# Two graph attention layers on one core: small matmul groups placed side by side on TensorE, and both PSUM banks of a group evicted by one ScalarE instruction

## The chip, the cores and the metric

The kernel runs on one core of a Trainium2 chip. The metric is the device time of one execution in microseconds (us), as the median of several runs. PE is TensorE, ACT ScalarE, DVE VectorE, POOL GpSimd, SP the engine that issues the DMAs.

## What is computed

128 graphs of 64 nodes with 384 features pass two attention layers, each with a residual and a normalisation over the features (cut from the reference; `jnp` throughout):

```
x = layernorm(x + L0(x, adj));  x = layernorm(x + L1(x, adj))
# L0: 6 heads of 64
q, k, v = x @ Wq + bq, x @ Wk + bk, x @ Wv + bv
probs = softmax(q @ k.T / 8 + where(adj, 0, -9e15));  L0 = (probs @ v) @ Wf + bf
# L1: 12 heads of 32
h = x @ W;  th = tanh(h);  attn = th @ w_src + (th @ w_dst).T
attn = softmax(where(adj, leaky_relu(attn, 0.2), -999))
feat = elu(attn @ h + b);  gate = sigmoid(x @ H_w.T + H_b)
L1 = gate * feat + (1 - gate) * x
```

## The kernel before, in words

The 8192 tokens are cut into 32 chunks of 256 (four graphs). The work is a software pipeline that is written out by hand: `steps` (L249) calls, for each engine, a function `step(T, par, on)` for T = 0 to 35, and `on(k)` says whether chunk T - k exists. A step does the projections and scores of chunk T, the first attention's values and normalisation of chunk T - 1, the second layer's products of T - 2, its softmax and values of T - 3, and the last normalisation of T - 4. Steps 6 and up run in a loop of two steps each, so every second step ends with a branch. Within a step each engine works strictly in the order in which its function is written; all ordering between engines is by semaphores, and `wait` and `wait_apart` turn a chunk number into a count. `wait_apart` also waits for several semaphores at once.

PE's list in a step (L749 to L868) is, with the names used below: q and k products, three groups (L715 to L717, three matmuls for each piece, since both sides are split into a high and a low part); between the first and the second the four logits matmuls (L765); the **x1 transposes** (L731, 12 matmuls of 64x64); the **v** products, 18 of 384 columns; **t0**, the transposes of the first attention's probabilities s0 (L787, 12); **s0**, the scores (L796, 48); **pv0**, probabilities times v (L810, 48); the **h** products, 18; the transposes of z and of h (L731, 12 each); the **wf** products, 18; the **terms** (L841); the **gate** products in three groups of 9, with **t1**, the transposes of the second attention's probabilities a1 (L731, 12 for each half of the tokens), behind the first and the second group; **pv1**, probabilities times h (L868, 96).

PSUM is four pairs of two banks. A transpose group writes both banks of a pair, and ACT then evicts it: p0T (L528), x1h and x1T (L515, L518), thT (L552), el (L493), p1T (L573), each by two instructions, one a bank. res (L557), the output, is read by ACT from the pair that holds z transposed, after POOL's chain of five small operations (L407 to L436) has made rstd and shift. On DVE the step begins with the elu of chunk T - 4 (L604), which waits for ACT's el and exp, goes on to gated (L612) and z (L616), then the leaky, mask and row maximum of both halves of the second softmax (L625 to L630), the first softmax (L641, L645), cl (L650), the row sum and the reciprocals of the second softmax (L653, L656) and the first normalisation (L596 to L689). POOL subtracts the row maxima, multiplies by reciprocals (L429, L439) and makes the low parts xl and x1l.

Of the kernel before, what the change touches and what calls it, by code (L numbers as in the profile page):

```python
# [6 lines left out]
def graph_attention_pair(nc, x_tok, x_feat, adj_heads, adj_nodes, wq, bq, wk, bk, wv, bv, wf, bf,  # L7
# [48 lines left out]
    with ctx:  # L56
# [157 lines left out]

        def upto(T, k, per, n):
            return T * per + (n - k * per)
# [153 lines left out]
        def _(pool):  # L370
# [26 lines left out]
            def input_low(T, par, on, k):  # L397
                i = (par + k) % 2
                wait(pool, s_xh, T, on, k, 1, 1)
                wait(pool, s_v, T, on, k + 2, 2, 2)  # L400
                pool.tensor_tensor(xl[i][:, :, :], xt[i][:, :, :], xh[i][:, :, :].bitcast(F32),  # L401
                                   ALU.subtract).then_inc(s_xl, 1)

            def inverse_std(T, on, k, s_moments, s_eps, s_done, n, eps):

                wait(pool, s_moments, T, on, k, 2, 2)
                pool.tensor_tensor(ve[n][:, :], mv[n][:, :, 1], eps, ALU.add).then_inc(s_eps, 1)  # L407
                wait(pool, s_eps, T, on, k, 1, 1)
                pool.tensor_tensor(rstd[n][:, :], ve[n][:, :], power[:, :], ALU.pow).then_inc(s_done, 1)  # L409

            def step(T, par, on):
                if on(3):
                    wait(pool, s_max1, T, on, 3, 2, 1)
                    pool.tensor_tensor(a1_part(0), a1_part(0), stat1(0, 0), ALU.subtract).then_inc(s_sub1, 1)  # L414
                if on(2):
                    wait(pool, s_x1t_sb, T, on, 2, 2, 2)
                    wait(pool, s_gate, T, on, 3, 3, 3)
                    pool.tensor_tensor(x1l[:, :, :], x1T[par][:, :, :], x1h[:, :, :].bitcast(F32), ALU.subtract).then_inc(s_x1l, 1)  # L418
                if on(3):
                    wait(pool, s_max1, T, on, 3, 2, 2)  # L420
                    pool.tensor_tensor(a1_part(1), a1_part(1), stat1(0, 1), ALU.subtract).then_inc(s_sub1, 1)  # L421
                if on(-1):
                    input_low(T, par, on, -1)
# [3 lines left out]
                if on(3):  # L427
                    wait(pool, s_rec1, T, on, 3, 2, 2)
                    pool.tensor_tensor(a1_part(1), a1_part(1), stat1(2, 1), ALU.mult).then_inc(s_p1b, 1)  # L429
                if on(4):  # L430
                    inverse_std(T, on, 4, s_mv2, s_ve2, s_rstd2, 1, eps_last[:, :])
                    wait(pool, s_rstd2, T, on, 4, 1, 1)
                    wait(pool, s_res, T, on, 5, 2, 2)
                    pool.tensor_tensor(ve[1][:, :], mv[1][:, :, 0], rstd[1][:, :], ALU.mult).then_inc(s_mean2, 1)
                    wait(pool, s_mean2, T, on, 4, 1, 1)
                    pool.tensor_tensor(shift[:, :], zero[:, :], ve[1][:, :], ALU.subtract).then_inc(s_shift2, 1)  # L436
# [3 lines left out]
                if on(1):  # L440
                    inverse_std(T, on, 1, s_mv, s_ve, s_rstd, 0, eps_first[:, :])
# [8 lines left out]
            input_low(-1, 1, lambda k: k == -1, -1)  # L450
# [3 lines left out]
        def _(act):  # L454
# [10 lines left out]
            def input_high(T, par, on, k):  # L465
                i = (par + k) % 2
                wait_dma(act, s_x_in, T, par, on, k)
                wait(act, s_v, T, on, k + 2, 2, 2)
                act.activation(xh[i][:, :, :], xt[i][:, :, :], ACT.Copy).then_inc(s_xh, 1)  # L469

            def exp1(T, on, part):
                wait(act, s_sub1, T, on, 3, 2, part + 1)
                act.activation(a1_part(part), a1_part(part), ACT.Exp).then_inc(s_exp1, 1)  # L473

            def leaky(T, on):

                if on(3):
                    for part in range(2):
                        wait(act, s_logit, T, on, 3, 2, part + 1)
                        wait(act, s_t1, T, on, 4, 2, 2)  # L480
                        act.activation(a1_half(part), logits(part), ACT.Copy, scale=ALPHA).then_inc(s_slope, 1)

            input_high(-1, 1, lambda k: k == -1, -1)
# [4 lines left out]
            def step(T, par, on):  # L488
                if on(4):
                    for g in range(G):  # L490
                        wait(act, s_pv1, T, on, 4, 1, 1)
                        wait(act, s_u1, T, on, 5, 2, 2)
                        act.activation(tokens_of(el, g), six(bank[2 + g]), ACT.Relu,  # L493
                                       bias=b1_neg[:, :], scale=-1.0).then_inc(s_neg, 1)
                    wait(act, s_neg, T, on, 4, 2, 2)
                    act.activation(el[:, :, :], el[:, :, :], ACT.Exp, scale=-1.0).then_inc(s_el, 1)  # L496
                if on(0):
                    for m in range(KT):
                        wait(act, s_qk, T, on, 0, 3, m + 1)
                        wait(act, s_s0, T, on, 1, 1, 1)  # L500
# [28 lines left out]
                if on(3):  # L529
                    exp1(T, on, 0)  # L530
# [373 lines left out]
```

## Time and profile before

| | before |
|---|---|
| median of 3 runs | 1004.43 us (1002.65 to 1004.71) |
| the profiled execution | 1002.98 us, span 1001.2 us |
| mean granted clock of PE | 0.967 of full speed |
| busy: PE, DVE, ACT, POOL | 907.4, 757.6, 626.1, 504.9 us |
| PE's weight loads (beside PE) | 817.9 us |

The profile is of one execution. Busy time is the sum of an engine's instructions, an idle time is put down to the instruction that ended it, and matmul ends are modelled, so that neighbouring matmuls overlap: the steps of PE are read from starts.

### The profile page before, as it was taken

To read this page: it belongs to the slowest core of one execution; us is meant where nothing else is said; L and a number is where in the kernel's file an instruction comes from. 1 tells how busy PE (TensorE), PEld (TensorE's weight loads), DVE (VectorE), ACT (ScalarE), POOL (GpSimd) and SP (SyncE) were. 2 spreads that over 40 slices of the span, in tenths; PEclk is the share of its full clock that TensorE was granted. 3 is DMA by queue.
4 is the path that set the end of the run, shared out by engine and by line. 5 is a ranking of instruction groups with operands and counts; after the bars stand their busy time and mean duration, and the time that the engine had idled before them with its cause. 6 is when DMAs were issued, how large, how long until landed. Compare 5 with 4: busy or idle time off the path is not lost. (4 is left out here: it accounts for less than half of the span.)

```text
span 1001.2 us, 33245 instructions
## 1 busy us (share of the span) xinstructions
PE 907.4 (91%) x13094; PEld 817.9 (82%) x13094; DVE 757.6 (76%) x1229; ACT 626.1 (63%) x1256; POOL 504.9 (50%) x467
## 2 busy tenths in 40 slices
PE   4799999999999999999999999999999999996541
PEld 4788988988889888888888898888988888885431
DVE  2446887887888778778887787788878778887653
ACT  4345676666666666666666666666766666665442
POOL 3445554456655454565555446655444466543221
PEclk9999999999999999999999999999999999997775
DMA  7201111111011111111111111111111111000000
GB/s 202 81 22 38 39 57 55 56 55 46 27 35 54 54 54 54 54 34 38 36 54 54 54 54 54 32 39 36 54 54 54 54 54 33 24 6 23 23 21 32
DMA packets 51613, 47.39 MB, mean 47 GB/s; under 512 B 18800, under 2 KB 51440, under 8 KB 51568
## 3 DMA queue, kind: packets, MB, share of 16 engines
q1 hardware_dynamic: 51568, 46.76, 15.6%
q8 instruction: 32, 0.52, 0.2%
q14 instruction: 13, 0.11, 0.0%
HBM read 32.58 MB, written 14.16 MB: 47 GB/s over the span
## 5 line engine op out<-in xcount | busy, mean ns | idle before, releaser
L414 POOL TENSOR_TENSOR a<-a,st 128x768 f32<-128x768 f32 x32 | 47.2, 1476 | 314.7 <-DVE st L630 314.7
L715 PE MATMUL pair<-xh,wq_hi 128*128 128x256 f32 x288 | 87.4, 303 | 20.4 <-POOL xl L401 14.4
L502 ACT ACTIVATE qT<-pair,bq_col 128x256 f32<-128x256 f32 x96 | 45.6, 475 | 93.0 <-PE pair L717 93.0
L689 DVE TENSOR_SCALAR x<-y,mv,rstd 128x384 f32<-128x384 f32 x64 | 74.1, 1197 | 34.6 <-POOL rstd L409 34.6
L557 ACT ACTIVATE res<-pair,shift,rstd 128x384 f32<-128x384 f32 x64 | 39.5, 668 | 91.8 <-POOL shift L436 91.8
L715 PE MATMUL pair<-x1h,hw_hi 128*128 128x256 f32 x288 | 90.0, 313 | 0.0
L604 DVE SCALAR_TENSOR_TENSOR u<-el,b_neg,pair 128x384 f32<-128x384 f32 x64 | 36.4, 611 | 61.9 <-ACT el L496 61.9
L715 PE MATMUL pair<-xh,wk_hi 128*128 128x256 f32 x288 | 80.9, 281 | 0.0
L716 PE MATMUL pair<-xl,wq_hi 128*128 128x256 f32 x288 | 80.8, 281 | 0.0
L717 PE MATMUL pair<-xh,wq_lo 128*128 128x256 f32 x288 | 80.8, 280 | 0.0
L716 PE MATMUL pair<-xl,wk_hi 128*128 128x256 f32 x288 | 80.6, 280 | 0.0
L715 PEld LDWEIGHTS pair<-xh,wq_hi 128*128 128x128 f32 x288 | 54.4, 189 | 32.1 <-issue 28.7
L717 PE MATMUL pair<-xh,wk_lo 128*128 128x256 f32 x288 | 80.6, 280 | 0.0
L716 PE MATMUL pair<-x1l,hw_hi 128*128 128x256 f32 x288 | 80.2, 278 | 0.0
L717 PE MATMUL pair<-x1h,hw_lo 128*128 128x256 f32 x288 | 79.9, 278 | 0.0
L429 POOL TENSOR_TENSOR a<-a,st 128x768 f32<-128x768 f32 x32 | 67.8, 2119 | 23.2 <-DVE st L656 23.2
L715 PE MATMUL pair<-w_hi,x1h 128*128 128x384 f32 x192 | 69.9, 364 | 9.4 <-POOL x1l L418 9.4
L627 DVE COPY_PREDICATED_SCALAR a<-no_edge,masked_val 128x768 f32 x64 | 69.7, 1089 | 7.5 <-issue 2.6
L401 POOL TENSOR_TENSOR xl<-xt,xh 128x768 fp32r<-128x768 f32 x32 | 60.2, 1882 | 29.6 <-ACT xh L469 28.7
L715 PE MATMUL pair<-wf_hi,ch 128*128 128x384 f32 x192 | 69.0, 360 | 2.0 <-issue 2.0
L715 PEld LDWEIGHTS pair<-x1h,hw_hi 128*128 128x128 f32 x288 | 54.0, 187 | 17.4 <-DVE y L596 11.5
L715 PE MATMUL pair<-wv_hi,xh 128*128 128x384 f32 x192 | 68.0, 354 | 0.0
(129 smaller groups left out, 3111.1 us busy)
## 6 DMA issues: line engine op xcount, KB each, us to landing
xt<-x_feat SPq DMA_DIRECT2D x32, 384.0 KB, 3.4
xtok<-x_tok SPq DMA_DIRECT2D x32, 384.0 KB, 4.0
out<-res SPq DMA_DIRECT2D x32, 384.0 KB, 2.5
terms_scratch<-terms SPq DMA_DIRECT2D x96, 16.0 KB
adj<-adj_heads SPq DMA_DIRECT2D x32, 32.0 KB, 3.1
adj<-adj_nodes SPq DMA_DIRECT2D x64, 16.0 KB, 3.1
sum_left<-terms_scratch SPq DMA_DIRECT2D x64, 12.0 KB
sum_right<-terms_scratch SPq DMA_DIRECT2D x32, 24.0 KB
```

Of the source, the lines that this page charges most:

```text
L401: pool.tensor_tensor(xl[i][:, :, :], xt[i][:, :, :], xh[i][:, :, :].bitcast(F32), ALU.subtract).then_inc(s_xl, 1)
L414: pool.tensor_tensor(a1_part(0), a1_part(0), stat1(0, 0), ALU.subtract).then_inc(s_sub1, 1)
L429: pool.tensor_tensor(a1_part(1), a1_part(1), stat1(2, 1), ALU.mult).then_inc(s_p1b, 1)
L502: act.activation(qT[:, m, :], b[:, 0:C], ACT.Identity, bias=bq_col[:, m:m + 1]).then_inc(s_qk_sb, 1)
L557: act.activation(res[par][:, g, :].rearrange("p (f h n) -> p h f n", h=2, n=N), rows_of(g), ACT.Identity, bias=shift[:, g:g + 1], scale=rs ...
L604: dve.scalar_tensor_tensor(tokens_of(u, g), tokens_of(el, g), b1_neg1[:, :], six(bank[2 + g]), ALU.add, ALU.max).then_inc(s_u1, 1)
L627: dve.copy_predicated(a1[:, j, :], no_edge[:, :].unsqueeze(1).broadcast_to([P, J1 // 2, C]), masked_val[:, :].unsqueeze(2).broadcast_to([P ...
L689: dve.tensor_scalar(x1[:, g, :], y[:, g, :], mv[0][:, g, 0:1], rstd[0][:, g:g + 1], ALU.subtract, ALU.mult).then_inc(s_x1, 1)
L715: pe.matmul(out_ap, lh, rh, start=(k == 0), stop=False)
L716: pe.matmul(out_ap, lh, rl, start=False, stop=False)
L717: mm = pe.matmul(out_ap, ll, rh, start=False, stop=(k == KT - 1))
```

## The change

The bodies of `step` on ACT, DVE and POOL are cut into one small function for each operation, and called in a new order. PE's list changes in two places, with the waits that follow from other banks: t0 stands behind the x1 transposes and writes the fourth pair (banks 6 and 7) instead of the second, and both t1 groups stand behind the terms, ahead of all gate products. ACT evicts p0T, x1h, x1T, thT, el and each p1T by one instruction over both banks; res, q, k, v, h, ch and gate stay as they were.

```
+        def both(i):
+            return pair[i][:, :, 0:KT * P].rearrange("p b (s n) -> p s b n", n=N)
...
 # PE
                 if on(2):
                     wait_apart(pe, *last(T, on, (s_x1, 2, 2, 2)),
-                               *last(T, on, (s_u1, 4, 2, 2), (s_terms_lo, 3, 1, 1), (s_t0_sb, 2, 2, 2)))
+                               *last(T, on, (s_u1, 4, 2, 2), (s_terms_lo, 3, 1, 1)))
                     flipped(2, lambda i: x1[:, i % G, i // G * P:(i // G + 1) * P], KT * G).then_inc(s_x1t, 1)
+                if on(1):
+                    wait_apart(pe, *last(T, on, (s_p0, 1, 1, 1)), *last(T, on, (s_lrelu, 3, 2, 2), (s_cl, 2, 2, 2)))
+                    for i in range(2 * J0):
+                        for c in range(2):
+                            r, j = slice(c * N, (c + 1) * N), i % J0
+                            mm = pe.transpose(bank[6 + c][:, i * N:(i + 1) * N], s0[prev][r, i // J0, j * P:(j + 1) * P], ident[r, r])
+                    mm.then_inc(s_t0, 1)
...
-                if on(1):
-                    wait_apart(pe, *last(T, on, (s_p0, 1, 1, 1)), *last(T, on, (s_x1t_sb, 2, 2, 2)))
...
-                    mm.then_inc(s_t0, 1)
...
+                if on(3):
+                    wait_apart(pe, *last(T, on, (s_p1a, 3, 1, 1)), *last(T, on, (s_p1b, 3, 1, 1)),
+                               *last(T, on, (s_s0_sb, 0, 2, 2), (s_lrelu, 3, 2, 1)))
+                    flipped(4, lambda j: a1[:, j, 0:P], J1).then_inc(s_t1, 1)
+                    wait_apart(pe, *last(T, on, (s_res, 4, 2, 2), (s_cl, 1, 2, 2)))
+                    flipped(6, lambda j: a1[:, j, P:2 * P], J1).then_inc(s_t1, 1)
                 for m in range(KT):
...
-                    if on(3) and m < G:
-                        g = m
...
-                        flipped(4 + 2 * g, lambda j: a1[:, j, g * P:(g + 1) * P], J1).then_inc(s_t1, 1)
 # ACT, one of the six evictions
-                    for g in range(G):
...
-                        act.activation(p0T[:, g, :, :, :].rearrange("p h j n -> p (h j) n"), six(bank[2 + g]), ACT.Copy).then_inc(s_t0_sb, 1)
+                    act.activation(p0T[:, :, :, :, :].rearrange("p c h j n -> p c (h j n)"), pair[3][:, :, 0:KT * P], ACT.Copy).then_inc(s_t0_sb, 2)
 # ACT, the new order
+                below_zero, exp_below, q_out 0, k_out 0, slope 0, slope 1, x_high, q_out 1, k_out 1, q_out 2, k_out 2,
+                x1_high, probs0_out, x1_out, v_out 0, exp1 0, v_out 1, ctx_high 0, ctx_high 1, exp1 1, h_out 0, h_out 1,
+                exp0, tanh, result 0, result 1, terms_high, probs1_out 0, probs1_out 1, gate_out 0, gate_out 1, gate_out 2
 # POOL, the tail of the new order
+                second_probs1, z_inverse_std, z_shift, y_inverse_std, probs0, biased_x
```

The calls of the new order are listed here without their arguments, the steps' other calls are in the rows below. Of the new names, `below_zero` and `exp_below` make el, `x_high` makes xh, `result` makes res, `ctx_high` makes ch, `probs0_out` and `probs1_out` make p0T and p1T.

How the rows move on PE around the x1 transposes, in one step of the loop (ident in a row marks a transpose; pair1 and pair3 are the second and the fourth pair). Before:

```order
L731 MATMUL pair1<-ident,x1 128x64 x11
...
L715 MATMUL pair0<-wv_hi,xh0 128x384 [waits s_qk_sb]
...
L787 MATMUL pair1<-ident,s0_1 128x64 [waits s_x1t_sb,s_p0,s_const]
L787 MATMUL pair1<-ident,s0_1 128x64 x11
L796 MATMUL pair2<-kT,qT 64x64 x24
...
L810 MATMUL pair3<-p0T,v1 64x64 [waits s_t0_sb,s_lrelu,s_v_sb,s_const]
```

In the changed kernel, on PE, the same piece:

```order
L893 MATMUL pair1<-ident,x1 128x64 x11
...
L939 MATMUL pair3<-ident,s0_1 128x64 [waits s_lrelu,s_p0,s_const]
L939 MATMUL pair3<-ident,s0_1 128x64 x11
...
L877 MATMUL pair0<-wv_hi,xh0 128x384 [waits s_qk_sb]
...
L958 MATMUL pair2<-kT,qT 64x64 x24
L971 MATMUL pair3<-p0T,v1 64x64 [waits s_t0_sb,s_v_sb,s_const]
```

t0 has gone from behind the v products to ahead of them, and its wait for x1T's eviction has become one for the leaky pass (s_lrelu).

On PE from the terms to pv1, before (s_res is counted up by the two res instructions of ACT):

```order
L841 MATMUL pair1<-thT,w_terms 32x256 x2
...
L715 MATMUL pair0<-x1h,hw_hi 128x256 [waits s_y]
...
L731 MATMUL pair2<-ident,a1 128x64 [waits s_p1b,s_s0_sb,s_p1a,s_const]
...
L731 MATMUL pair3<-ident,a1 128x64 [waits s_res,s_const]
...
L715 MATMUL pair0<-x1h,hw_hi 128x256 [waits s_gate_sb]
...
L868 MATMUL pair1<-p1T,h1 32x64 [waits s_t1b_sb,s_terms_lo,s_t1_sb,s_const]
```

In the changed kernel, on PE, the same piece:

```order
L1002 MATMUL pair1<-thT,w_terms 32x256 x2
...
L893 MATMUL pair2<-ident,a1 128x64 [waits s_p1b,s_s0_sb,s_p1a,s_const]
L893 MATMUL pair2<-ident,a1 128x64 x11
L893 MATMUL pair3<-ident,a1 128x64 [waits s_res,s_const]
L893 MATMUL pair3<-ident,a1 128x64 x11
...
L877 MATMUL pair0<-x1h,hw_hi 128x256 [waits s_y]
...
L877 MATMUL pair0<-x1h,hw_hi 128x256 [waits s_gate_sb]
...
L1027 MATMUL pair1<-p1T,h1 32x64 [waits s_t1b_sb,s_terms_lo,s_t1_sb,s_const]
```

Both t1 groups stand together ahead of the gate products, and the wait for res stands two gate groups earlier.

On DVE the first half of a step, before:

```order
L604 SCALAR_TENSOR_TENSOR u<-el,b1_neg1,pair1 128x6x64 x2
L607 SCALAR_TENSOR_TENSOR u<-u,b1_col,x1T1 128x768
L612 SCALAR_TENSOR_TENSOR u<-gate1,u 128x768
L616 SCALAR_TENSOR_TENSOR z<-x1T1,u 128x768
L621 TENSOR_SCALAR no_edge<-adj1_0 128x256
L625 TENSOR_TENSOR a1<-a1,pair2 128x768
L627 COPY_PREDICATED a1<-no_edge,masked_val 128x768
L630 TENSOR_REDUCE st1<-a1 128x12
L625 TENSOR_TENSOR a1<-a1,pair3 128x768
```

In the changed kernel, on DVE, the same piece:

```order
L742 TENSOR_SCALAR no_edge<-adj1_0 128x256
L781 SCALAR_TENSOR_TENSOR u<-el,b1_neg1,pair1 128x6x64 x2
L787 SCALAR_TENSOR_TENSOR u<-u,b1_col,x1T1 128x768
L747 TENSOR_TENSOR a1<-a1,pair2 128x768
L794 SCALAR_TENSOR_TENSOR u<-gate1,u 128x768
L753 COPY_PREDICATED a1<-no_edge,masked_val 128x768
L747 TENSOR_TENSOR a1<-a1,pair3 128x768
L759 TENSOR_REDUCE st1<-a1 128x12
L801 SCALAR_TENSOR_TENSOR z<-x1T1,u 128x768
```

The second leaky pass (the TENSOR_TENSOR with pair3) has moved ahead of the first row maximum and of z, and operations on a1 and on u alternate. In the second half of the step the order is now: row sum, the first scores pass, a reciprocal, the second scores pass, cl, the first softmax's row maximum, cl, the mask bias, the second row sum and the second reciprocal, on which POOL's multiplication L429 (now `second_probs1`) and then z's deviation and shift follow.

## Rows read from the trace of the kernel before

**Rows 1.** The page: busy time, share of the span and instructions of each engine

```profile
PE 907.4 (91%) x13094; PEld 817.9 (82%) x13094; DVE 757.6 (76%) x1229; ACT 626.1 (63%) x1256; POOL 504.9 (50%) x467
```

**Rows 2.** Equal stretches: length, busy of PE, PEld, DVE, ACT, POOL, clock, DMA share, GB/s

```profile
500.00:600.00 100.00, 97.72 (x1442) 88.39 (x1442) 80.95 (x130) 67.53 (x139) 49.39 (x46) 1.00 0.18 54
...
960.00:980.00 20.00, 3.86 (x120) 3.10 (x118) 14.03 (x21) 6.13 (x10) 4.78 (x3) 0.63 0.03 8
```

**Rows 3.** Timeline of PE, pv1 of steps 4 and 31: start, us, engine, line

```profile
131.11 1.17 PE L868 MATMUL pair<-p1T,h 64*32 64x64 f32 x96
...
904.49 1.16 PE L868 MATMUL pair<-p1T,h 64*32 64x64 f32 x96
```

**Rows 4.** Waits of PE: us in total, times, longest us

```profile
PE pair L810 <- ACT p0T L528: 9.4, 31, 0.3
```

**Rows 5.** Timeline of PE in one step, and the x1 transposes of the next

```profile
516.45 0.58 PE L787 MATMUL pair<-ident,s 64*128 64x64 f32 x12
516.96 0.93 PE L796 MATMUL pair<-kT,qT 64*64 64x64 f32 x48
518.20 0.93 PE L810 MATMUL pair<-p0T,v 64*64 64x64 f32 x48 [0.31 <-ACT p0T L528]
519.05 0.44 PE L715 MATMUL pair<-w_hi,x1h 128*128 128x384 f32 x1
...
522.66 0.59 PE L731 MATMUL pair<-ident,z 64*128 64x64 f32 x12 [0.21 <-DVE cl L650]
523.08 0.59 PE L731 MATMUL pair<-ident,h 64*128 64x64 f32 x12
...
526.96 0.63 PE L841 MATMUL pair<-thT,w_terms 128*32 128x256 f32 x6
527.52 0.38 PE L715 MATMUL pair<-x1h,hw_hi 128*128 128x256 f32 x1
...
528.55 0.28 PE L717 MATMUL pair<-x1h,hw_lo 128*128 128x256 f32 x1
528.76 0.59 PE L731 MATMUL pair<-ident,a 64*128 64x64 f32 x12
529.28 0.38 PE L715 MATMUL pair<-x1h,hw_hi 128*128 128x256 f32 x1
529.50 0.28 PE L716 MATMUL pair<-x1l,hw_hi 128*128 128x256 f32 x1
...
532.29 1.16 PE L868 MATMUL pair<-p1T,h 64*32 64x64 f32 x96
...
541.04 0.59 PE L731 MATMUL pair<-ident,x 64*128 64x64 f32 x12
```

**Rows 6.** Timeline of ACT in the same step: p0T, res and el, two instructions each

```profile
517.07 0.87 ACT L528 ACTIVATE p0T<-pair 128x384 f32<-128x384 f32 x2
...
527.51 1.23 ACT L557 ACTIVATE res<-pair,shift,rstd 128x384 f32<-128x384 f32 x2 [2.73 <-POOL shift L436]
...
533.57 1.05 ACT L493 ACTIVATE el<-pair,b_neg 128x384 f32<-128x384 f32 x2 [0.71 <-PE pair L868]
```

**Rows 7.** Groups by line: one ACT pass over both banks, busy us, mean ns

```profile
L481 ACT ACTIVATE a<-pair 128x768 f32<-128x768 f32 x64 | 48.4, 816 | 1.4 <-PE pair L765 1.4
```

**Rows 8.** Timeline of DVE in the same step, and the second leaky pass of the next

```profile
521.50 1.01 DVE L650 TENSOR_TENSOR cl<-pair,ch 128x384 fp32r<-128x384 f32 x2
522.43 0.94 DVE L653 TENSOR_REDUCE st<-a 128x12 f32<-128x768 f32 x1
523.28 0.35 DVE L656 RECIPROCAL st<-st 128x12 f32<-128x12 f32 x2
...
542.98 0.94 DVE L625 TENSOR_TENSOR a<-a,pair 128x768 f32<-128x768 f32 x1
```

**Rows 9.** Timeline of POOL in the same step: the multiplication ahead of shift, and shift

```profile
523.71 2.12 POOL L429 TENSOR_TENSOR a<-a,st 128x768 f32<-128x768 f32 x1 [0.57 <-DVE st L656]
...
527.20 0.20 POOL L436 TENSOR_TENSOR shift<-zero,ve 128x2 f32<-128x2 f32 x1
```

More of the change, by code:

```diff
@@ L395, in _, with x_low, sub0 @@
             mark_rows(1)
[L397 to L423, printed above, removed]
+            def x_low(T, par, on, k=-1):
+                if on(k):
+                    i = (par + k) % 2
+                    wait(pool, s_xh, T, on, k, 1, 1)
+                    wait(pool, s_v, T, on, k + 2, 2, 2)
+                    pool.tensor_tensor(xl[i][:, :, :], xt[i][:, :, :], xh[i][:, :, :].bitcast(F32),
+                                       ALU.subtract).then_inc(s_xl, 1)
+            def sub0(T, par, on):
                 if on(0):
@@ new lines, in gate_out, with slope @@
+            def gate_out(T, par, on, m):
+                if on(2):
+                    wait(act, s_gate, T, on, 2, 3, m + 1)
+                    wait(act, s_gated, T, on, 4, 1, 1)
+                    act.activation(gate[par][:, m, :], bank[1 - m % 2][:, 0:C], ACT.Tanh,
+                                   bias=hb_half[:, m:m + 1], scale=0.5).then_inc(s_gate_sb, 1)
+            def slope(T, par, on, part):
+                if on(3):
+                    wait(act, s_logit, T, on, 3, 2, part + 1)
+                    wait(act, s_t1, T, on, 4, 2, 2)
+                    act.activation(a1_half(part), logits(part), ACT.Copy, scale=ALPHA).then_inc(s_slope, 1)
@@ new lines, in result, with weights_high @@
+            def result(T, par, on, g):
+                if on(4):
+                    wait(act, s_shift2, T, on, 4, 1, 1)
+                    wait_dma(act, s_out, T, par, on, 6)
+                    act.activation(res[par][:, g, :].rearrange("p (f h n) -> p h f n", h=2, n=N), rows_of(g), ACT.Identity,
+                                   bias=shift[:, g:g + 1], scale=rstd[1][:, g:g + 1]).then_inc(s_res, 1)
+            def weights_high(T, par, on):
+                if on(0) and not on(1):
+                    for n in range(3, len(ORDER)):
+                        high_half(n)
@@ L559, in step @@
[L559 to L573 removed]
+                below_zero(T, par, on)
@@ new lines, in leaky, with mask1 @@
+            def leaky(T, par, on, part):
+                if on(3):
+                    wait(dve, s_slope, T, on, 3, 2, part + 1)
+                    dve.tensor_tensor(a1_half(part), a1_half(part), logits(part), ALU.max).then_inc(s_lrelu, 1)
+            def mask1(T, par, on, part):
+                if on(3):
+                    j = slice(part * J1 // 2, (part + 1) * J1 // 2)
+                    wait_apart(dve, *last(T, on, (s_lrelu, 3, 2, part + 1)), *last(T, on, (s_no_edge, 3, 1, 1)))
+                    dve.copy_predicated(a1[:, j, :], no_edge[:, :].unsqueeze(1).broadcast_to([P, J1 // 2, C]),
+                                        masked_val[:, :].unsqueeze(2).broadcast_to([P, J1 // 2, C])).then_inc(s_msk1, 1)
```

507 lines of the change are left out of this document (296 added, 211 removed).

## The prediction

> **What bounds the kernel now.** I read the page first for the shares, then the stretches of equal length, then the waits of PE, then one step of the loop on each engine. The page [rows 1] shows PE busy 91% of the span and DVE 76%; the stretch from 500 to 600 us [rows 2] shows what that average hides: PE is busy 97.7 of 100 us there, with the granted clock at 1.00 (2.4 GHz). Between pv1 of step 4 and pv1 of step 31, 131.11 and 904.49 us [rows 3], lie 27 steps: 28.64 us each. So a step is as long as PE's list of work, and only what shortens that list, or makes PE wait, counts.
>
> Two things on PE are not work. First, the waits [rows 4]: 31 times PE stands before pv0 for p0T, 0.3 us each. Second, the price of going from large products to a small group and back. It is read from starts in one step [rows 5]. The 12 transposes of z, with those of h right behind them, take 522.66 to 523.08, 0.42 us. The 12 transposes of a1 that stand alone between two gate products begin 0.21 us after the last product's start (528.55 to 528.76), where the gate's own pitch is 0.12, then take 0.52 to the next product (529.28), whose successor follows only after 0.22 (529.50).
>
> **The change on PE, step by step.** (a) t0, the transposes of s0, move from behind the v products to behind the x1 transposes. Alone they cost 516.45 to 516.96, 0.51 us; beside another group 0.42. That saves 0.09. (b) With t0 some 4 us earlier, p0T is evicted before pv0 asks. Now s0 to pv0 is 516.96 to 518.20, 1.24 us; 48 small matmuls need 0.85 (518.20 to 519.05). That saves 0.39. (c) Both t1 groups move out of the gate products to behind the terms. From terms to pv1 it is 526.96 to 532.29, 5.33 us. Afterwards: terms 0.56 (526.96 to 527.52), t1 of group 0 0.42, of group 1 0.52, then 27 gate products in one piece, whose 26 pitches are 0.22 and 25 x 0.116 (from 527.52 to 528.55, eight pitches of which one is 0.22), 3.12 us, and 0.21 into pv1: 4.83. That saves 0.50. Together 0.97 us a step, if nothing new waits.
>
> **The evictions.** Two ScalarE instructions for the two banks of p0T take 0.87 us, the two of el 1.05 [rows 6]; one instruction over 768 columns of the same pair takes 0.82 (the slope, [rows 7]). For the five pairs that read without a bias I take 0.82; for el, with its bias, the bounds are 0.82 and 1.05, and I take 0.90, since a bias column costs el something now. Nearly all of it is worth nothing: ScalarE is off PE's path and idles at several places a step. Only el counts, as the start of VectorE's step: 0.15 us.
>
> **What the change makes PE wait for.** Three waits are nearer than before.
>
> t0 now needs the second leaky pass of VectorE, because it goes to the banks that the logits stood in. In the step without a loop branch that pass ends at 542.98 + 0.94 = 543.92 [rows 8], and t0 is due at 541.04 + 0.42 = 541.46 [rows 5]. The new order puts z and the first row maximum behind it (0.85 each, as the row sum of as many columns in the same rows) and no_edge, which I take at 0.2, ahead of the whole list into idle time; it starts 0.15 earlier and parts four pairs that now wait for each other's result (some 0.15 each): it ends near 541.3. That just fits, with some 0.15 us left for the signal; up to 0.2 of wait is possible.
>
> z itself comes some 2.7 us later, and with it x1T's eviction, then x1l on POOL. By the same pitches x1l ends near 517.5 where h now begins at 518.57, so 1 us covers it.
>
> The third does not fit. t1 of group 1 goes to the banks that hold z transposed, so it needs both res evictions. Before, it came behind two gate groups; now it comes right behind the first t1. In the frame of the step shown, h starts 0.48 us earlier, at 518.57, terms at 526.48, the first t1 at 527.04, and the second is due at 527.46. The way to res starts from pv0, which ends at 518.65: ScalarE's first ch by 519.24 (0.1 + 0.49), then VectorE in its new order cl 0.46, row maximum 0.85, cl 0.46 (two cl in 521.50 to 522.43), the mask bias, at most a cl's 0.46 with its 256 columns and taken at 0.40, the row sum 0.95, the reciprocal 0.25 [rows 8], 0.06 and 0.08 of signals: POOL starts its multiplication (L429) at 522.75, against 523.71 now [rows 9]. From there to the end of shift POOL takes 3.69 (523.71 to 527.20 + 0.20) in the same order as before: 526.44. ScalarE follows after 0.11 and takes 1.23 for both res [rows 6]: 527.78. A signal from ScalarE to PE costs 0.1 to 0.26 (p0T ended at 517.94 and pv0 began at 518.20), so t1 goes at about 527.93. **PE waits 0.47 us in every step from 4 to 31.** Behind it on PE stand the 27 gate products and pv1, and with pv1 the next step's el. This wait is measured from pv0 of the same step, so it takes the same from each step and does not grow.
>
> On POOL the inverse deviation of y is moved past the multiplication p0; that multiplication then waits for the reciprocal that VectorE now does between the two normalisations. It ends some 6 us before t0 asks. xh's move on ScalarE into the idle time between k0 and q1 makes xl earlier only. SP issues the same DMAs; terms_low comes about 0.9 us earlier and so does the exchange behind it. All this I cost at nothing.
>
> **The sum.** Steps 4 to 31: 28 x (0.97 - 0.47) = 14.0. Steps 1 to 3, without that wait (no res yet): 3 x 0.48 + 0.50 = 1.9. The four steps that drain the pipeline are no longer bound by PE; el's 0.15 in each gives 0.6, and I leave 2 us to either side there and in the fill. 16.5 us off the profiled execution's 1002.98: 986.5. The median of the runs, 1004.43, lies 1.45 above that execution; by it the same sum gives 987.9. I forecast **987**.
>
> **Rivals.** *No new wait.* If VectorE's way to the reciprocal is 0.5 us shorter than I priced it, all 0.97 stays: 28 x 0.97 + 2.5 = 29.7, 973. For it: I priced several overlaps from one neighbour. Against: 3.69 + 1.34 us on POOL and ScalarE are rows, not guesses.
>
> *The merging saves less.* If going into and out of a small group costs the same wherever it stands, only (b) stays: 0.39 x 31 = 12 less what is left of the wait for res, which shrinks as PE comes later; then about 993. Against it is the 0.42 of z beside h.
>
> *Res gets later, and the kernel slower.* The place is VectorE between pv0 and the second reciprocal. If one more pass over 768 columns (0.95) falls ahead of that reciprocal, as a wait for exp1 would do by shifting the row sum, the wait becomes 1.42 and each step loses 0.45: 28 x 0.45 - 2.5 = 10 us, 1013. It decides from a res that ends 0.5 us later than 527.78. For it: VectorE's list has hardly a gap from el to there. Against: by the same pitches the second part of exp1 ends 1 us before that row sum asks for it.
>
> *The clock falls.* In the drain, 960 to 980 us, PE is busy 3.9 of 20 us and the granted clock is 0.63 [rows 2], a mean of its two levels, 1.2 and 2.4 GHz. The new stretch of terms, 24 transposes and a wait has no large product in it; if PE came out of it at 1.2 GHz, the 27 gate products would take twice 3.1 us: 28 x 3.1 = 87 us more, 1073. Against: 500 to 600 us shows 1.00 [rows 2], with 24 transposes of z and h side by side in every step. The Trainium skill ("TensorE: Matmul & The Clock Gate", Part 4: PE-mode transpose) says that transposes do not count as PE activity as matmuls do, which speaks for this rival; the 1.00 beside z and h speaks against its weight here.
>
> **How the numbers follow.** Forecast 0.62; no new wait 0.14; merging saves less 0.10; res later 0.12; clock 0.02. A measurement of this kernel tells about 0.2% (2 us; the three runs span 2.06) from no change. Faster takes the first three nearly whole, 0.84; a res only 0.4 to 0.5 late gives 0.05 for the same; slower has the rest, 0.11. The range: a wait of 0.05 at best gives 974.5, one of 0.85, with the drain's 2 us against me, 999.
>
> **What would show it.** Right: pv0 without a wait for p0T; PE's second t1 waiting about 0.47 us for res in 28 steps; 27 gate products in a row; a step of about 28.1 us; the granted clock still 1.00. t0 waiting for the leaky pass over 0.2 us, h waiting for x1l, or no wait for res would show a step of mine wrong. A step over 28.6 us would make the prediction wrong.

## The result, and the profile after

The changed kernel takes 1015.55 us in the median of four runs (1013.36 to 1027.01), the kernel before 1003.84 beside it: a ratio of 1.0144, with a 95% interval of 1.009 to 1.0199. It is 1.4% slower, and the interval sets that clear of no change; the forecast was 987. The profile is that of an execution of 1013.65 us.

The page's line of busy times, to be read beside [rows 1]:

```profile
PE 889.9 (88%) x13094; PEld 811.2 (80%) x13094; DVE 732.4 (72%) x1229; ACT 604.7 (60%) x1032; POOL 531.8 (53%) x467
```

PE has 17.5 us less to do, as a merging of groups should give. DVE has 25 us less with the same 1229 instructions: its normalisation (L689, now L729) falls from 74.1 to 28.4 us, while its mask bias rises from 15.3 to 45.0. POOL has 26.9 us more, although it issues the same 467 instructions.

The two equal stretches of [rows 2], with the same columns (length, busy of PE, PEld, DVE, ACT and POOL, clock, DMA share, GB/s):

```profile
500.00:600.00 100.00, 93.02 (x1415) 84.70 (x1415) 75.06 (x134) 62.58 (x108) 56.75 (x51) 1.00 0.16 48
960.00:980.00 20.00, 11.20 (x183) 9.63 (x181) 7.29 (x13) 8.87 (x14) 2.48 (x5) 0.80 0.09 26
```

PE is busy 93.0 of 100 us in place of 97.7. The loop is no longer PE's list alone. The timeline of PE gives pv1 of steps 4 and 31, as [rows 3] did (start, us, engine, line):

```profile
130.51 1.17 PE L1027 MATMUL pair<-p1T,h 64*32 64x64 f32 x96
...
913.69 1.27 PE L1027 MATMUL pair<-p1T,h 64*32 64x64 f32 x96
```

27 steps in 783.18 us are 29.01 each, where there were 28.64: 9.8 us of the 10.4 by which the span grew. What PE stands for is in its waits (total us, times, longest):

```profile
PE pair L893 <- ACT res L611: 43.1, 29, 1.9
...
PE pair L971 <- ACT p0T L533: 1.0, 1, 1.0
```

The wait for p0T [rows 4] is gone from the loop. The wait for res has come, as forecast, but it is three times as long. The same piece of one step as in [rows 5], on PE:

```profile
522.88 0.93 PE L958 MATMUL pair<-kT,qT 64*64 64x64 f32 x48
523.62 0.88 PE L971 MATMUL pair<-p0T,v 64*64 64x64 f32 x48
524.43 0.45 PE L877 MATMUL pair<-w_hi,x1h 128*128 128x384 f32 x1
...
532.32 0.63 PE L1002 MATMUL pair<-thT,w_terms 128*32 128x256 f32 x6
532.88 0.59 PE L893 MATMUL pair<-ident,a 64*128 64x64 f32 x12
534.95 0.59 PE L893 MATMUL pair<-ident,a 64*128 64x64 f32 x12 [1.48 <-ACT res L611]
535.47 0.38 PE L877 MATMUL pair<-x1h,hw_hi 128*128 128x256 f32 x1
...
538.74 1.17 PE L1027 MATMUL pair<-p1T,h 64*32 64x64 f32 x96
```

s0 to pv0 takes 0.74 us in place of 1.24, and the 27 gate products stand in one piece of 3.27 us. Then the second t1 waits 1.48. The reason is on DVE, in the same step (compare [rows 8]; L675 is the mask bias, L764 the second row sum of probabilities 1):

```profile
525.74 0.94 DVE L690 TENSOR_REDUCE st<-s 128x12 f32<-128x768 f32 x1
526.60 0.55 DVE L706 TENSOR_TENSOR cl<-pair,ch 128x384 fp32r<-128x384 f32 x1
527.06 1.47 DVE L675 TENSOR_SCALAR bias_m<-adj 128x256 f32<-128x256 uint8 x1
528.46 0.94 DVE L764 TENSOR_REDUCE st<-a 128x12 f32<-128x768 f32 x1
529.43 0.23 DVE L769 RECIPROCAL st<-st 128x12 f32<-128x12 f32 x1
...
531.33 0.95 DVE L774 TENSOR_TENSOR a<-a,st 128x768 f32<-128x768 f32 x1
```

and on POOL (compare [rows 9]; L416 subtracts for probabilities 0, L453 is the second multiplication of probabilities 1, L460 the power of z):

```profile
525.10 1.86 POOL L410 TENSOR_TENSOR xl<-xt,xh 128x768 fp32r<-128x768 f32 x1
526.90 1.49 POOL L416 TENSOR_TENSOR s<-s,st 128x768 f32<-128x768 f32 x1
529.74 1.47 POOL L453 TENSOR_TENSOR a<-a,st 128x768 f32<-128x768 f32 x1 [1.35 <-DVE st L769]
531.17 0.20 POOL L458 TENSOR_TENSOR ve<-mv,eps_last 128x2 f32<-128x2 f32 x1
531.44 1.39 POOL L460 TENSOR_TENSOR rstd<-ve,power 128x2 f32<-128x2 f32 x1
...
533.26 0.19 POOL L468 TENSOR_TENSOR shift<-zero,ve 128x2 f32<-128x2 f32 x1
```

The mask bias, 256 columns, begins 0.16 us after POOL has begun L416, and ends at 528.53, 0.15 us behind the end of L416 (528.39). The power of two columns begins 0.11 us after DVE's multiplication L774 and takes twice the 0.70 us that it took before; L774 ends at 532.28, the power 0.55 later. So DVE and POOL seem to exclude each other, and whoever comes second waits. This is theory P. Its rivals: the chain to res is long whatever the order (theory L), or what is lost is the clock (theory M). For M there is a trace, too: in the step from 188.17 to 218.95 us, 30.78 long, the clock fell in the gates (columns as above):

```profile
211.00:214.00 3.00, 1.52 (x30) 1.00 (x30) 1.32 (x3) 1.82 (x4) 0.83 (x3) 1.00 0.02 5
214.00:217.90 3.90, 3.90 (x24) 3.83 (x21) 2.80 (x9) 1.54 (x3) 1.27 (x3) 0.56 0.37 120
```

0.56 of full speed is nearly the lower of the two levels (1.2 GHz), and the gates took 4.88 us in place of 3.27.

### The profile page after: what moved, and what is told of

It is laid out like the page before. It is cut to its first block and busy times, and to the rows that moved or that the text cites. A ratio compares the mean times of both kernels' runs of the same rounds, so it can differ in the third digit from the quotient of the medians.

```text
span 1011.6 us, 33094 instructions
## 1 busy us (share of the span) xinstructions
PE 889.9 (88%) x13094; PEld 811.2 (80%) x13094; DVE 732.4 (72%) x1229; ACT 604.7 (60%) x1032; POOL 531.8 (53%) x467
## 5 line engine op out<-in xcount | busy, mean ns | idle before, releaser
L448 POOL TENSOR_TENSOR a<-a,st 128x768 f32<-128x768 f32 x64 | 114.4, 1788 | 216.1 <-DVE st L759 216.1
L877 PE MATMUL pair<-x1h,hw_hi 128*128 128x256 f32 x288 | 85.0, 295 | 0.0
L893 PEld LDWEIGHTS pair<-ident,a 64*128 64x128 f32 x768 | 30.2, 142 | 66.4 <-issue 66.4
L893 PE MATMUL pair<-ident,a 64*128 64x64 f32 x768 | 37.9, 233 | 50.2 <-ACT res L611 43.1
L575 ACT ACTIVATE gate<-pair,hb_half 128x256 f32<-128x256 f32 x96 | 45.6, 475 | 49.7 <-PE pair L879 49.5
L764 DVE TENSOR_REDUCE st<-a 128x12 f32<-128x768 f32 x64 | 60.6, 947 | 19.0 <-ACT a L587 19.0
L435 POOL TENSOR_TENSOR ve<-mv,eps_first 128x2 f32<-128x2 f32 x32 | 6.2, 195 | 127.3 <-DVE mv L723 127.3
L453 POOL TENSOR_TENSOR a<-a,st 128x768 f32<-128x768 f32 x32 | 47.2, 1474 | 44.6 <-DVE st L769 44.5
```

Of the source, the lines that this page charges most:

```text
L435: pool.tensor_tensor(ve[0][:, :], mv[0][:, :, 1], eps_first[:, :], ALU.add).then_inc(s_ve, 1)
L448: pool.tensor_tensor(a1_part(part), a1_part(part), stat1(0, part), ALU.subtract).then_inc(s_sub1, 1)
L575: act.activation(gate[par][:, m, :], bank[1 - m % 2][:, 0:C], ACT.Tanh, bias=hb_half[:, m:m + 1], scale=0.5).then_inc(s_gate_sb, 1)
L764: dve.tensor_reduce(stat1_out(1, part), a1_part(part), AX.X, ALU.add).then_inc(s_sum1, 1)
L877: pe.matmul(out_ap, lh, rh, start=(k == 0), stop=False)
L893: mm = pe.transpose(bank[bk + half][:, i * N:(i + 1) * N], left(i)[r, :], ident[r, r])
```

## The experiments

Their kernels start from the changed one unless the text says otherwise. Wait, mask bias and power are read in each profile as above; a step is the mean from pv1 of step 4 to pv1 of step 31. Ratios are to the kernel before, on the same chip.

| kernel | us, median | ratio, 95% interval | step | PE's wait for res, us in all, times | mask bias, median | z power, median |
|---|---|---|---|---|---|---|
| before | 1003.84 | 1 | 28.64 | 1.7, 1 | 0.49 | 0.70 |
| changed | 1015.55 | 1.0144 (1.009 to 1.0199) | 29.01 | 43.1, 29 | 1.48 | 1.38 |
| mask bias early | 965.15 | 0.9631 (0.9614 to 0.9647) | 27.34 | 3.5, 2 | 0.29 | 0.70 |
| mask bias late | 965.38 | 0.9626 (0.9612 to 0.964) | 27.34 | 3.5, 2 | 0.33 | 0.70 |
| t0 alone | 984.51 | 0.9824 (0.9805 to 0.9843) | 28.04 | 1.8, 1 | 1.50 | 1.33 |
| t1 alone | 1011.35 | 1.0099 (1.0082 to 1.0115) | 28.88 | 20.4, 29 | 1.32 | 0.70 |
| t1 and mask bias early | 989.87 | 0.9869 (0.9849 to 0.9889) | 28.07 | 3.7, 2 | 0.29 | 0.70 |
| before, mask bias early | 1002.97 | 1.0006 (0.9995 to 1.0017) | 28.64 | none in the loop | 0.28 | 0.70 |
| first multiplication early | 1007.99 | 1.007 (1.0048 to 1.0093) | 28.88 | 40.0, 29 | 1.48 | 0.70 |
| res later | 1062.49 | 1.0602 (1.0587 to 1.0617) | 30.63 | 63.2, 31 | 1.49 | two of them |
| mask bias early, drain split | 966.35 | 0.9631 (0.9618 to 0.9644) | 27.34 | 1.8, 1 | 0.29 | 0.70 |
| mask bias early, two evictions | 979.68 | 0.9764 (0.9752 to 0.9777) | 27.80 | 11.3, 23 | 0.29 | 0.70 |
| changed, again | 1019.73 | 1.0165 (1.0152 to 1.0178) | 29.49 | 43.0, 29 | 1.48 | 1.38 |

**The mask bias moved to where DVE is idle.**

```diff
                 missing_edges(T, par, on)
+                edge_bias(T, par, on)
                 elu(T, par, on, 0)
...
                 ctx_low(T, par, on, 1)
-                edge_bias(T, par, on)
                 sum1(T, par, on, 1)
```

> The changed kernel with one line moved: the mask bias (DVE) stands right behind no_edge at the step's start, where DVE waits 2.7 us for el anyway, in place of between the second cl and the second row sum. Theory P (two engines exclude each other): the 1.47 us of the mask bias were 0.25 of work and 1.2 of standing behind POOL's subtraction for probabilities 0. Without it the row sum starts 1.4 us earlier, POOL's second multiplication begins as soon as that subtraction ends (about 528.4 in place of 529.74 in the step shown), the z power no longer lies beside DVE's first multiplication (0.7 us in place of 1.39), shift ends about 2 us earlier, and the second t1 waits under 0.1 us: steps of 27.5 us, total 974 us (970 to 980). Theory L (the chain is long whatever the order; the bias costs the 0.4 us that was priced): the wait falls from 1.48 to about 1.0 us, total 1001 us. Theory M (what is lost is the clock, which falls after the stretch of transposes): the total stays above 1000 us and spreads over 10 us as the changed kernel's runs do.

One moved line turns 1.4% slower into 3.7% faster: 965.15 us. The group of L675 in the profile of the changed kernel (min, median and max in ns, first and last start):

```profile
L675 DVE TENSOR_SCALAR bias_m<-adj x32: 283/1481/1580, 13.8 to 874.9; 128x256 f32<-128x256 uint8 x32
```

and in this one's:

```profile
L675 DVE TENSOR_SCALAR bias_m<-adj x32: 231/290/292, 13.4 to 814.0; 128x256 f32<-128x256 uint8 x32
```

POOL in a step of this kernel, whose pv1 began at 512.57:

```profile
529.59 1.47 POOL L416 TENSOR_TENSOR s<-s,st 128x768 f32<-128x768 f32 x1
531.02 1.48 POOL L453 TENSOR_TENSOR a<-a,st 128x768 f32<-128x768 f32 x1
532.46 0.19 POOL L458 TENSOR_TENSOR ve<-mv,eps_last 128x2 f32<-128x2 f32 x1
532.73 0.70 POOL L460 TENSOR_TENSOR rstd<-ve,power 128x2 f32<-128x2 f32 x1
...
533.86 0.20 POOL L468 TENSOR_TENSOR shift<-zero,ve 128x2 f32<-128x2 f32 x1
```

L453 follows L416 without a gap, where it stood 1.35 us before, and the power is back at 0.70. Shift ends 21.49 us after pv1's start, in a step of the same kind of the changed kernel 23.54 (538.74 to 562.28; two kinds of step alternate in the loop, 0.44 us apart). The lost time has not all gone: at its new place the mask bias runs ahead of POOL's multiplication L421, which now takes 1.98 us in the median, in the changed kernel 1.78, but nobody waits for L421. PE no longer waits for res in the loop, and its step is 27.34. L and M fall as explanations of the loss. The total is 9 us better than P's number: the step is 0.16 better (4.5 us), and I had counted from a kernel before that is 1.6 us faster on this chip. The rest, some 3 us, I did not trace.

**The mask bias moved back by one place only**, behind the second reciprocal. It tells whether it needs idle time of DVE, or only to be first at the memory and off the way to the row sum.

```diff
-                edge_bias(T, par, on)
                 sum1(T, par, on, 1)
                 recip1(T, par, on, 1)
+                edge_bias(T, par, on)
                 z_stats(T, par, on, 0)
```

> The changed kernel with the mask bias moved one place back on DVE, from ahead of the second row sum to behind the second reciprocal, where POOL starts its second multiplication at the same moment. Theory P: the row sum starts 1.4 us earlier and is never behind POOL. If the mask bias gets to the shared memory first, it takes 0.25 us and POOL's multiplication 0.2 us longer: no wait for res, total 967 us (964 to 971). If POOL gets there first, the mask bias takes about 1.4 us and the z statistics stand behind it: shift about 1 us earlier than in the changed kernel, a wait for res of 0.3 to 0.6 us, total 980 us (972 to 988). Theory L (the mask bias costs its 0.4 us there): wait 1.0 us, total 1001 us.

It got ahead of POOL's second multiplication. The timeline of DVE in one step has the mask bias:

```profile
531.06 0.33 DVE L675 TENSOR_SCALAR bias_m<-adj 128x256 f32<-128x256 uint8 x1
```

and that of POOL the subtraction L416 and the second multiplication, 0.05 us longer than without the mask bias:

```profile
529.77 1.47 POOL L416 TENSOR_TENSOR s<-s,st 128x768 f32<-128x768 f32 x1
531.20 1.52 POOL L453 TENSOR_TENSOR a<-a,st 128x768 f32<-128x768 f32 x1
```

L416 came before it, though: the mask bias begins 0.18 us before L416 ends (531.24) and ends 0.15 us behind that end, as in the changed kernel. It waited only for what was left of L416. 965.38 us: as good as the early place.

**The mask bias early in the kernel before**, as a control.

```diff
             def step(T, par, on):
+                if on(-1):
+                    mask0(T, par, on, -1)
                 if on(4):
...
-                if on(-1):
-                    mask0(T, par, on, -1)
                 if on(3):
```

> The kernel before, with only the mask bias moved to the start of DVE's step, ahead of the elu operations. Theory P: there PE reaches the second t1 well after res, so nobody waits for the chain that the mask bias stands in; total 1002 us, within 3 us of the kernel before. If the mask bias were worth its time wherever it stands (the rival to the wait for res), the total would be 990 us or less.

A ratio of 1.0006: no difference, as P has it. The mask bias costs time only where PE waits for the chain that it stands in.

**The power taken away from DVE's multiplication.** Here the mask bias stays; the multiplication L774 goes in front of the z statistics.

```diff
                 recip1(T, par, on, 1)
+                first_probs1(T, par, on)
                 z_stats(T, par, on, 0)
...
                 residual(T, par, on, 0)
-                first_probs1(T, par, on)
                 residual(T, par, on, 1)
```

> The changed kernel with DVE's first multiplication of probabilities 1 (two inputs in SBUF) moved from between the two residual adds to right behind the second reciprocal, ahead of the z statistics; the mask bias stays where it is. Theory P: it now lies beside POOL's second multiplication, which goes back to 2.1 us (from 1.47), while the z power goes back to 0.7 us (from 1.39); the two cancel, the wait for res stays within 0.3 us of 1.48, total 1015 us (1008 to 1022). Theory L (durations belong to the operations): POOL's second multiplication stays 1.47 and the power 1.39, and the z statistics are 0.87 us later, wait about 1.6 to 1.9, total 1022 us.

The group of POOL's second multiplication in the changed kernel's profile:

```profile
L453 POOL TENSOR_TENSOR a<-a,st x32: 1471/1474/1476, 94.5 to 988.6; 128x768 f32<-128x768 f32 x32
```

The same group and that of the power in this kernel's:

```profile
L453 POOL TENSOR_TENSOR a<-a,st x32: 2054/2059/2061, 94.4 to 983.2; 128x768 f32<-128x768 f32 x32
...
L460 POOL TENSOR_TENSOR rstd<-ve,power x32: 688/700/702, 123.9 to 1000.6; 128x2 f32<-128x2 f32 x32
```

The 0.6 us move from one operation to the other, in all 32 instances: the durations belong to the neighbours, not to the operations. The wait is 1.39 in place of 1.48. The total, 1007.99, lies at P's lower end: 0.07 us a step less than the changed kernel's full-clock steps (28.88 against 28.95), no step of the loop with a fallen clock, and a step of the drain of 28.72 us in place of 30.61.

**Each half of the change alone.** First t0 alone, with the t1 groups back between the gate products, and on ScalarE their evictions between those of the gates:

```diff
-                    flipped(4, lambda j: a1[:, j, 0:P], J1).then_inc(s_t1, 1)
-                    wait_apart(pe, *last(T, on, (s_res, 4, 2, 2), (s_cl, 1, 2, 2)))
-                    flipped(6, lambda j: a1[:, j, P:2 * P], J1).then_inc(s_t1, 1)
                 for m in range(KT):
...
+                    if on(3) and m < G:
...
+                        flipped(4 + 2 * m, lambda j: a1[:, j, m * P:(m + 1) * P], J1).then_inc(s_t1, 1)
```

> The changed kernel with the two t1 groups put back between the gate products (ACT: gate 0, p1T 0, gate 1, p1T 1, gate 2, as before the change); t0 stays beside the x1 transposes, one ScalarE instruction empties both banks. Theories P and L: the second t1 comes some 3 us later than res, so no wait for res; what t0 saves is kept (0.09 + 0.39 us per step, 31 steps, 15 us), the step is 28.1 to 28.2 us, total 989 us (985 to 993), although mask bias and z power still take 1.4 us each. Theory M: the clock does not fall either, since no transposes stand behind the terms; also about 989 us. If the merged evictions or the lists of DVE and POOL themselves cost time, the total is 1000 us or more.

984.51 us with a step of 28.04: 0.60 us saved, while mask bias and power are as slow as in the changed kernel. Nobody waits for them there.

Then t1 alone, with t0 back behind v, in the banks of the x1 transposes, and the waits that follow from that:

```diff
-                            mm = pe.transpose(bank[6 + c][:, i * N:(i + 1) * N], s0[prev][r, i // J0, j * P:(j + 1) * P], ident[r, r])
...
+                            mm = pe.transpose(bank[2 + c][:, i * N:(i + 1) * N], s0[prev][r, i // J0, j * P:(j + 1) * P], ident[r, r])
...
-                probs0_out(T, par, on)
                 x1_out(T, par, on)
...
                 v_out(T, par, on, 1)
+                probs0_out(T, par, on)
```

> The changed kernel with t0 put back behind the v products, in the banks of x1 transposes, with p0T emptied behind v; both t1 groups stay merged ahead of the gates. Theory P: the wait for res stays, since PE now reaches the second t1 later by 0.5 us but everything behind pv0 is later by as much; about 1.4 us per step; the 15 us of t0 are lost too, total 1030 us (1022 to 1040). Theory L: the same. Theory M: the same, with a clock below 0.965. If t0 beside x1 transposes is what makes res late, the wait falls under 0.7 us and the total is under 1010 us.

This missed by 19 us: 1011.35, with a wait of 0.64 in place of 1.4. The timeline of PE has pv0 and the second t1 of one step:

```profile
521.46 0.93 PE L972 MATMUL pair<-p0T,v 64*64 64x64 f32 x48 [0.33 <-ACT p0T L533]
...
531.99 0.59 PE L893 MATMUL pair<-ident,a 64*128 64x64 f32 x12 [0.64 <-ACT res L611]
```

that of DVE the multiplication ahead of it:

```profile
529.21 0.96 DVE L774 TENSOR_TENSOR a<-a,st 128x768 f32<-128x768 f32 x1
```

and that of POOL the power and shift:

```profile
529.16 0.70 POOL L460 TENSOR_TENSOR rstd<-ve,power 128x2 f32<-128x2 f32 x1
...
530.30 0.20 POOL L468 TENSOR_TENSOR shift<-zero,ve 128x2 f32<-128x2 f32 x1
```

pv0 comes 0.7 us later here, and still shift ends at the same time: 23.95 us after pv1's start (506.55 to 530.50), in the changed kernel 23.98 (509.47 to 533.45). From pv0's start to the end of shift it is 9.04 us here (521.46 to 530.50) and 9.83 there (523.62 to 533.45). Of that difference 0.69 is the power, which here begins 0.05 us ahead of DVE's multiplication and takes 0.70. So the wait did fall under 0.7, as the last sentence of the expectation has it for a late res by t0's doing, but that is the order in which the two engines meet: with t0 forward, the chain gets longer by about as much as t0 brings it forward. That is why the whole change is no better than its worse half.

Last, t1 alone with the mask bias early, both edits as above:

> The kernel of the run with t1 alone (t0 back behind v), with the mask bias moved behind no_edge as well. Theory P: without the wait for res the merging of t1 is worth 0.57 us per step by itself, and the step is that of the kernel with the bias moved (27.33 us) plus what t0 is worth (0.6 us): 27.9 us, total 984 us (979 to 989). If merging t1 does not pay by itself and the 37 us of the kernel with the bias moved are t0's and the bias's, the total is 995 us or more.

The step is 28.07, so merging t1 saves 0.57 us by itself, and t0 and t1 together 1.30 (28.64 to 27.34). With no mask bias in the chain, t0 does bring res forward: from pv0's start to the end of shift it is 7.80 us here and 7.78 in the run with the mask bias early alone, and shift ends 22.18 and 21.49 us after pv1's start in steps of the same kind. The total, 989.87, is 6 us above the expectation. 0.17 us a step is 4.6 us of it. In its profile pv1 of step 4 stands at 134.74, against 130.52 in the run with t0 alone; why the fill is longer there I did not follow up.

**The clock.** One more power on POOL, whose result nobody uses, makes res later and leaves PE's work as it is:

```diff
+                    pool.tensor_tensor(spare[:, :], ve[1][:, :], power[:, :], ALU.pow)
                     pool.tensor_tensor(rstd[1][:, :], ve[1][:, :], power[:, :], ALU.pow).then_inc(s_rstd2, 1)
```

> The changed kernel with one more power of 128x2 on POOL ahead of z's power (its result is used by nobody), so res comes 0.7 us later and nothing else is added on PE, ACT or DVE. Theory P: the wait for res grows by 0.7 us in 29 steps, total 1036 us (1030 to 1042). Theory M (the clock falls once PE stands long enough behind the terms and the first t1): the granted clock falls in most steps, the gates run at half clock there (1.9 us a step more), the total is 1060 us or more and the mean granted clock under 0.94.

Both happened. The wait is 2.13 us, 0.65 more. And 1062.49 us is 26 more than P alone. Two neighbouring steps around the gates (columns of [rows 2]):

```profile
525.00:528.00 3.00, 1.82 (x17) 1.74 (x18) 1.67 (x3) 2.81 (x5) 0.00 (x0) 0.74 0.28 104
528.00:531.50 3.50, 3.50 (x24) 3.43 (x22) 1.49 (x7) 0.95 (x2) 2.25 (x3) 0.73 0.21 51
556.00:559.00 3.00, 1.12 (x17) 1.08 (x18) 0.97 (x2) 2.50 (x5) 0.31 (x2) 1.00 0.05 18
559.00:561.70 2.70, 2.70 (x25) 2.66 (x23) 1.60 (x7) 1.34 (x3) 0.89 (x2) 1.00 0.46 144
```

In every other step the clock falls behind the wait, to a mean of 0.73 between the two levels, and the gates take 4.72 us there against 3.39 in the next step. So M holds as an addition that grows with the wait: 0.65 of wait and half of 1.33 make 1.3 of the 1.6 us that a step grew by.

The changed kernel itself, run again beside the others:

> The changed kernel as it is, for its time and its clock beside the other kernels of this chip. Theory P: 1.0144 of the kernel before, 1015 us. Its clock falls in some steps and not in others, so its times spread: at 1.6 us for a step whose gates run at half clock, 1013 to 1027 us, with the mean granted clock going down as the time goes up.

1019.73 us (1018.16 to 1034.4), mean clock 0.942 to 0.958. The profiled execution, 1025.49 us, has 9 steps of 27 that are 1.6 us longer than the rest; that of 1013.65 us has one. One of the nine, 30.45 us from pv1 to pv1, in its last 2.3 us (columns as above):

```profile
449.00:451.30 2.30, 2.30 (x15) 2.27 (x13) 1.15 (x4) 0.48 (x1) 1.57 (x2) 0.63 0.09 21
```

Without them the step is 28.95 us in both (29.01 less 1.6 / 27, 29.49 less 9 x 1.6 / 27). I had expected the first median again and was 5 us off: what a run gets of the fallen clock is not steady. With the mask bias early five runs lie within 3.7 us.

**The drain.** In the run with the mask bias early, PE still waits for res in the drain. There the t1 groups now stand between the gate products, and ScalarE's evictions follow that order.

```diff
-                if on(3):
+                if on(3) and on(0):
...
                     flipped(6, lambda j: a1[:, j, P:2 * P], J1).then_inc(s_t1, 1)
...
+                    if on(3) and not on(0) and m < G:
```

> The kernel with the mask bias moved behind no_edge, and in the last steps, which load no new graphs (the drain), the t1 groups stand between the gate products again. In the drain of the kernel with the bias moved PE waits 1.8 us for res and then runs the gates at half clock (31.2 us from pv1 to pv1 in place of 27.7). Theory: both go, total 962 us (960 to 964). If the clock of that step falls for lack of work in the drain whatever the order, the total stays 965 us.

Not so: 966.35. In the profile one of the two waits is gone, and from pv1 of step 31 to the end it is 95.4 us in place of 98.1, but pv1 of step 31 itself came 1.8 us later, from a longer fill. If the drain's gain is real, these runs don't show it.

**Two ScalarE instructions again** for p0T, x1h, x1T, thT, el and p1T, on top of the early mask bias, with thT as the pattern:

```diff
-                    act.activation(tokens_both(thT), both(1), ACT.Tanh).then_inc(s_th, 2)
+                    for g in range(G):
+                        act.activation(tokens_of(thT, g), six(bank[2 + g]), ACT.Tanh).then_inc(s_th, 1)
```

> The kernel with the mask bias moved behind no_edge, with p0T, x1h, x1T, thT, el and p1T each emptied by two ScalarE instructions again (7 more a step). What one instruction saves there is some 0.2 us each, 1.3 us of ACT a step. Theory: three of the pairs (p0T, x1h, x1T) stand ahead of pv0, whose second v is then emptied about 0.4 us later, el delays DVE's chain by 0.15 us, and p1T now has to be done within the gates: PE waits 0.3 to 0.5 us a step that it does not wait now, total 977 us (970 to 985). If ACT's idle time covers all of it, the total stays at 965 us.

The total, 979.68, is as expected, but the place is another: PE waits for res (11.3 us, 23 times), not for v or p1T. The timeline of DVE in such a step:

```profile
568.63 0.95 DVE L780 TENSOR_TENSOR a<-a,st 128x768 f32<-128x768 f32 x1
```

and that of POOL:

```profile
568.40 0.20 POOL L466 TENSOR_TENSOR ve<-mv,rstd 128x2 f32<-128x2 f32 x1 [0.16 <-POOL rstd L460]
568.68 0.96 POOL L468 TENSOR_TENSOR shift<-zero,ve 128x2 f32<-128x2 f32 x1
```

The second evictions make the chain on POOL a little later, and then the subtraction of two columns that makes shift comes 0.05 us behind DVE's multiplication: 0.96 us in place of 0.20. In the run with the mask bias early it begins 0.12 us ahead of it (533.86 against 533.99). The instructions saved are worth 14 us here (979.68 less 965.15), and what PE sees of it is the order in which two engines meet.

## Why the prediction was wrong

The forecast was 987, the range 974.5 to 999; 1015.55 lies outside.

- **t0, p0T and the merged t1** held. (a) and (b) were to save 0.48 us a step and save 0.60 alone; (c) was to save 0.50 and saves 0.57; together 1.30 against 0.97. The starts in a step with the mask bias early bear it out: 0.19 us less from pv1 to s0 than before, 0.48 from s0 to pv0, 0.57 from the terms to pv1. No wait for p0T is left in the loop, and t0 waits for the leaky pass nowhere in it.
- **The place of the new wait** held: the second t1 on PE, for res, in 29 steps. **Its size** failed: 0.47 forecast, 1.48 in the profile. The forecast counted from 0.42 us behind the first t1, the profile from that group's modelled end; counted as in the forecast it is 1.65 (532.88 + 0.42 to 534.95). 1.30 saved and 1.65 waited make a step 0.35 longer, and the full-clock steps grew by 0.31 (28.64 to 28.95).
- The term of the sum that failed is the mask bias, "at most a cl's 0.46 with its 256 columns and taken at 0.40". It holds DVE for 1.40 us (527.06 to 528.46), 1.0 more. From pv0's start to the end of shift the sum has 8.72 us (517.72 to 526.44) and the trace 9.83: the 1.0 is nearly all of the difference. I took the width as its price and did not look at what POOL would be doing when it came: the new order put it behind the row maximum that POOL's subtraction needs, and POOL begins that subtraction as soon as xl is done, at 526.90, 0.16 us ahead of the mask bias. The kernel with the bias moved, and with it no wait, shows that this term decides. The trace of the kernel before had a warning, its median above the bound of 0.46:

```profile
L589 DVE TENSOR_SCALAR bias_m<-adj x32: 231/490/1028, 14.2 to 861.0; 128x256 f32<-128x256 uint8 x32
```

- The 3.69 us on POOL from L429 to the end of shift came out as 3.71 (529.74 to 533.45), but by luck, through two errors that cancel: the multiplication fell from 2.12 [rows 9] to 1.47, since DVE's multiplication no longer lay beside it, and the power rose from 0.70 to 1.39, since it lay there now. So the 0.47 had no firm ground either. An estimate from the run with the mask bias early, where neither of the two is slow: res ends at 535.41 and the second t1 is due at 535.96, so 0.40 us of mask bias in the chain would have left hardly any wait.
- "This wait is measured from pv0 of the same step" held: from pv0's start to the end of shift it is 9.83 us in the changed kernel, 9.04 with t0 back in its old place, 7.78 and 7.80 in the two runs with the mask bias early. What the sum did not have is that this length changes when the two engines meet in another order.
- The rival "res gets later" came true in its place, its wait (1.42) and its time (1013), not in its mechanism: the row sum stood behind the mask bias, not behind exp1. That its number came out is luck. It had 0.12.
- The rival of the clock was given 0.02 and 87 us. It falls in some steps only: 1.6 us each, one in one profiled execution and 9 in another.
- el's and the other single evictions were called worth nothing but 0.15 us; put back in the fast version, all of them together cost 0.46 us a step, by way of the blocked subtraction.

## What to carry to other kernels

When an order moves, price the moved instruction by what the engine beside it will be doing at that moment, not by its width: look in the trace for the same operation with a wide spread between its shortest and its median time, as the mask bias had before (0.23 to 0.49 us, and 1.03 at most), and ask who ran beside the long ones. A saving on the engine that bounds the loop is only worth what the next chain leaves of it; merge groups only after asking which buffer's release now comes due earlier. And where a change that should pay does not, move the one instruction that grew before undoing the change.

## What the runs showed of the hardware

Some instructions of DVE and POOL exclude each other for their whole length, and the first one goes through. Come 0.16 us after L416 had begun, the mask bias took 1.47 us; come 0.18 us before L416's end, 0.33; it ended 0.15 us behind L416 both times. At the step's start it took 0.29, and POOL's L421 beside it 1.98. POOL's power of two columns took 0.70 or 1.39, its multiplication 1.47 or 2.06, its subtraction of two columns 0.20 or 0.96, each time by whether a DVE multiplication had begun just before. DVE's row maximum and row sums took 0.94 beside POOL as without it. The Trainium skill ("SBUF — State Buffer", Who interferes with whom) says this: the two engines share a pair of ports, it is held for the whole instruction by whichever issues first, a DVE instruction contends for it with two inputs in SBUF (against a GpSimd instruction that reads SBUF) or in a two-port mode, which tensor_scalar can enter, and tensor_reduce never contends on this chip. The trace agrees: the mask bias, a tensor_scalar, took 1.47 beside L416, the power 1.39 beside the multiplication of two SBUF inputs, the row maximum 0.94 beside L410. That the mask bias ran in a two-port mode no row shows. Read against the new order, the page would have pointed to it beforehand.

The granted clock can fall in the midst of a busy loop: it went from 1.00 to 0.56 behind the terms and two groups of 12 transposes with a wait of 1.48 us between them in one step of 27 in one execution, in 9 of 27 in another, in every other step with a wait of 2.13, and in no step of the loop with one of 0.64, nor in the one profiled execution with 1.39. The Trainium skill ("TensorE: Matmul & The Clock Gate", HAM oscillation — how this bites in real kernels) tells of a loop whose every tile starts at half clock after its wait; here it was part of the steps, at 1.3 to 1.6 us each, and what selects the steps stays open.
